# A graph kernel of three weighted hops and one gated convolution: sixteen indices in a load of SyncE, all five tiles of a shared group by SyncE, three buffers for Q's parts, the gate written to PSUM

### What does this kernel compute?

```python
h = relu(layernorm(x))
for _ in range(3):                                   # three hops
    h = segment_sum(h[src] * edge_weight[:, None], dst, 12500)
x = x + h
h = relu(layernorm(x))
z = concat([h[dst], h[src], edge_attr], -1)          # the convolution
msg = sigmoid(z @ Wf + bf) * softplus(z @ Ws + bs)
agg = segment_sum(msg, dst, 12500)
return x + relu((agg + h) @ Wm + bm)
```

### Which lines change?

`ROWS_IN_LOAD` goes from 8 to 16 and `BY_SYNC` from 4 to 5, so that SyncE fetches shared groups whole; it waits for `slot_free` and no longer for an index that ScalarE copied, and GpSimd has no part in shared groups. Q's parts get a third buffer, and the first one-hot matrices of the convolution are made between the batches. In the convolution the softplus term is taken before the gate's argument, the gate's exponential is written to PSUM, and TensorE waits for the messages before it overwrites z.

```diff
--- before.py
+++ after.py
-BY_SYNC = 4
-ROWS_IN_LOAD = 8
+BY_SYNC = GROUP
+ROWS_IN_LOAD = 16
+PARTS = 3
...
+    EVERY = STRETCH * GROUPS_IN_BODY + 1
+    FIRST_SHARED = (LEAD + STRETCH) * GROUPS_IN_BODY
...
         parts_out = [a.bitcast(BF16).rearrange("p (m n c) -> p m n c", m=BATCH, n=3)
-                     for a in (first_dst[:, BP:BP + 3 * BP // 2], scratch[:, 0:3 * BP // 2])]
+                     for a in (first_dst[:, BP:BP + 3 * BP // 2], scratch[:, 0:3 * BP // 2],
+                               scratch[:, 3 * BP // 2:3 * BP])]
         Q_WIN = 2 * GROUP * 3 * F2 // 2
-        rest = [w[:, Q_WIN:Q_WIN + BP].rearrange("p (m c) -> p m c", m=BATCH), batch_of(scratch, 2)]
+        rest = [w[:, Q_WIN:Q_WIN + BP].rearrange("p (m c) -> p m c", m=BATCH),
+                pick[:, 3:5, :, :].rearrange("p q j c -> p (q j c)")[:, 0:BP].rearrange("p (m c) -> p m c", m=BATCH)]
...
-                with sp.Fori(0, SHARED // 2) as i:
+                for s in range(2):
+                    fetch_rows(s, s)
+                with sp.Fori(1, SHARED // 2) as i:
                     for s in range(2):
-                        sp.wait_ge(shared_idx_ready, hop * SHARED + i * 2 + (s + 1))
+                        sp.wait_ge(slot_free, hop * TILES + i * (2 * EVERY * GROUP)
+                                   + (((s - 2) * EVERY + FIRST_SHARED + 1) * GROUP + CREDIT))
                         sp.sem_inc(sync_passed, 1)
                         fetch_rows(i * 2 + s, s)
...
+
+            def load_rows(g, s):
+                sp.dma_start(rows[:, s, :], rel_rows[:, bass.ds(g * G1, G1)].to_broadcast([P, G1])).then_inc(rows_loaded[s], 16)
+
+            load_rows(0, 0)
+            load_rows(1, 1)
             for b in range(RBATCH):
                 sp.wait_ge(q_kept, b + (CREDIT + 1))
-                sp.dma_start(rank_v[:, b * BATCH:(b + 1) * BATCH, :, :], parts_out[b % 2]).then_inc(q_stored[b % 2], 16)
-            for n in range(2):
-                sp.wait_ge(q_stored[n], 16 * (CREDIT + len(range(n, RBATCH, 2))))
-
-
-            def load_rows(g, s):
-                sp.dma_start(rows[:, s, :], rel_rows[:, bass.ds(g * G1, G1)].to_broadcast([P, G1])).then_inc(rows_loaded[s], 16)
-
-            load_rows(0, 0)
-            load_rows(1, 1)
...
-                def shared_group(k, s, last):
-                    pool.wait_ge(shared_idx_ready, hop * SHARED + k + 1)
-                    pool.sem_inc(pool_passed, 1)
-                    gather(shared_rows[:, s, BY_SYNC, :], h_table, idx_shared[:, s:s + 1], shared_gathered[s])
-
-                hop_order(pool, lambda r, k, end, last: gather_round(hop, r, k), shared_group)
+                hop_order(pool, lambda r, k, end, last: gather_round(hop, r, k), lambda k, s, last: None)
...
-                    if j < BY_SYNC:
-                        act.wait_ge(sync_rows[s][j], hop * (SHARED // 2 * 16 * P) + (k - s) * (8 * P) + 16 * P)
-                    else:
-                        act.wait_ge(shared_gathered[s], hop * (SHARED // 2 * 16) + (k - s) * 8 + 16)
+                    act.wait_ge(sync_rows[s][j], hop * (SHARED // 2 * 16 * P) + (k - s) * (8 * P) + 16 * P)
                     nc.scalar.activation(msg[:, SLOTS - 1, j, 0:FEAT], shared_rows[:, s, j, :], ACT.Copy,
                                          scale=w[:, bass.ds(t + j, 1)]).then_inc(slot_free, 1)
-                nc.scalar.copy(idx_shared[:, s:s + 1], src[:, bass.ds(t + (2 * GROUP + BY_SYNC), 1)]).then_inc(shared_idx_ready, 1)
...
+            nc.scalar.preload_act_table_set("natural_log_exp_and_others")
+
+            def first_part(b):
                 act.wait_ge(q_done, b + 1)
-                act.wait_ge(q_stored[s], (b - s) * 8 + 16 * CREDIT)
-                nc.scalar.copy(parts_out[s][:, :, 0, :], ps_b[s]).then_inc(part0_made, 1)
-
-            def second_part(b, s):
+                act.wait_ge(q_stored[b % PARTS], b // PARTS * 16 + 16 * CREDIT)
+                if b == 2:
+                    act.wait_ge(p_stored[0], 16 * (CREDIT + NBATCH // 2))
+                nc.scalar.copy(parts_out[b % PARTS][:, :, 0, :], ps_b[b % 2]).then_inc(part0_made, 1)
+
+            def second_part(b):
                 act.wait_ge(rest_made, b + 1)
-                nc.scalar.copy(parts_out[s][:, :, 1, :], rest[s]).then_inc(part1_made, 1)
+                nc.scalar.copy(parts_out[b % PARTS][:, :, 1, :], rest[b % 2]).then_inc(part1_made, 1)
...
-            def gate_of(g):
+            def gate_of(g, z):
+                act.wait_ge(soft_ready, g + 1)
                 act.wait_ge(gate_arg, g + 1)
-                nc.scalar.activation(lg[:, :, 0:FEAT], lg[:, :, 0:FEAT], ACT.Exp).then_inc(gate_ready, 1)
+                nc.scalar.activation(z[:, :, 0:FEAT], lg[:, :, 0:FEAT], ACT.Exp).then_inc(gate_ready, 1)
...
-                pe.wait_ge(z_read, g + (CREDIT - 1))
+                pe.wait_ge(msg_ready, g + (CREDIT - 1))
...
+                if b >= 2:
+                    dve.wait_ge(q_kept, b + (CREDIT - 1))
                 dve.wait_ge(part0_made, b + 1)
-                v.tensor_tensor(rest[b % 2], ps_b[b % 2], parts_out[b % 2][:, :, 0, :], ALU.subtract).then_inc(rest_made, 1)
+                v.tensor_tensor(rest[b % 2], ps_b[b % 2], parts_out[b % PARTS][:, :, 0, :], ALU.subtract).then_inc(rest_made, 1)
 
             def third_part(b):
                 dve.wait_ge(part1_made, b + 1)
-                s = b % 2
-                v.tensor_tensor(parts_out[s][:, :, 2, :], rest[s], parts_out[s][:, :, 1, :], ALU.subtract).then_inc(q_kept, 1)
+                out_at = parts_out[b % PARTS]
+                v.tensor_tensor(out_at[:, :, 2, :], rest[b % 2], out_at[:, :, 1, :], ALU.subtract).then_inc(q_kept, 1)
+
+            def turn_pick(g, s, loads):
+
+                dve.wait_ge(rows_loaded[s], loads * 16)
+                dve.wait_ge(z_done, g + (CREDIT - 1))
+                v.tensor_scalar(pick_t[:, s, :, :].rearrange("p j c -> p (j c)"), rows[:, s, :], part[:, 0:1], None,
+                                ALU.is_equal).then_inc(pick_t_ready, 1)
 
             for b in range(RBATCH + 1):
                 if b < RBATCH:
                     take_rest(b)
                 if b:
                     third_part(b - 1)
-            for n in range(2):
-                dve.wait_ge(q_stored[n], 16 * (CREDIT + len(range(n, RBATCH, 2))))
-                dve.wait_ge(p_stored[n], 16 * (CREDIT + NBATCH // 2))
+                if b == 1:
+                    step(v.tensor_copy(iota_conv, iota[:, :]))
+                if b in (2, 3, 4):
+                    make_picks(b - 2, b - 2, iota_conv)
+                if b in (5, 6):
+                    dve.wait_ge(p_stored[1], 16 * (CREDIT + NBATCH // 2))
+                    turn_pick(b - 5, b - 5, 1)
+            for n in range(PARTS):
+                dve.wait_ge(q_stored[n], 16 * (CREDIT + len(range(n, RBATCH, PARTS))))
             dve.wait_ge(acc_cleared, RBATCH)
...
+                v.scalar_tensor_tensor(out=lg[:, :, FEAT:F2], in0=z[:, :, FEAT:F2], scalar=0.0, in1=lg[:, :, FEAT:F2],
+                                       op0=ALU.max, op1=ALU.add).then_inc(soft_ready, 1)
                 v.scalar_tensor_tensor(out=lg[:, :, 0:FEAT], in0=z[:, :, 0:FEAT], scalar=0.0, in1=lg[:, :, 0:FEAT],
                                        op0=ALU.min, op1=ALU.subtract).then_inc(gate_arg, 1)
-                v.scalar_tensor_tensor(out=lg[:, :, FEAT:F2], in0=z[:, :, FEAT:F2], scalar=0.0, in1=lg[:, :, FEAT:F2],
-                                       op0=ALU.max, op1=ALU.add).then_inc(soft_ready, 1)
-
-            def messages(g, s):
+
+            def messages(g, s, z):
                 dve.wait_ge(gate_ready, g + 1)
                 dve.wait_ge(soft_ready, g + 1)
-                dve.sem_inc(z_read, 1)
-                v.tensor_tensor(msg[:, s, :, 0:FEAT], lg[:, :, 0:FEAT], lg[:, :, FEAT:F2], ALU.mult).then_inc(msg_ready, 1)
-
-            def turn_pick(g, s, loads):
-
-                dve.wait_ge(rows_loaded[s], loads * 16)
-                dve.wait_ge(z_done, g + (CREDIT - 1))
-                v.tensor_scalar(pick_t[:, s, :, :].rearrange("p j c -> p (j c)"), rows[:, s, :], part[:, 0:1], None,
-                                ALU.is_equal).then_inc(pick_t_ready, 1)
+                v.tensor_tensor(msg[:, s, :, 0:FEAT], z[:, :, 0:FEAT], lg[:, :, FEAT:F2], ALU.mult).then_inc(msg_ready, 1)
...
-            step(v.tensor_copy(iota_conv, iota[:, :]))
-            for g in range(3):
-                make_picks(g, g, iota_conv)
-            turn_pick(0, 0, 1)
-            turn_pick(1, 1, 1)
```

More of the change, by code:

```diff
@@ L107, in build @@
         idx = sb("idx", [P, BODY], I32)
-        idx_shared = sb("idx_shared", [P, 2], I32)
         msg = sb("msg", [P, SLOTS, GROUP, FEAT + 1])
@@ L154, in build @@
         e, lg = in_group[:, 2], in_group[:, 3]
-        pick_t = scratch[:, 4 * G1:5 * G1].bitcast(BF16).rearrange("p (s j c) -> p s j c", s=2, j=GROUP)
```

(46 more changed lines are left out.)

### Where does the old version spend its time?

The page is one execution under the profiler, slowest core; times in us unless marked ns, Lnnn a source line. Parts: engine busy times, 40 slices in busy tenths (PEclk is TensorE's granted clock), DMA queues, the critical chain, the costliest instruction groups (busy, mean ns, idle before and its releaser), DMA issues.

```text
span 16137.4 us, 296426 instructions
## 1 busy us (share of the span) xinstructions
PE 9517.2 (59%) x42864; PEld 5538.2 (34%) x42864; DVE 7363.3 (46%) x18759; ACT 5536.8 (34%) x16754; POOL 11864.3 (74%) x12629
## 2 busy tenths in 40 slices
PE   4555555555555555555555555555557677767777
PEld 2222222223222222222322222222246566656666
DVE  4333333333333333333333333333347777777776
ACT  2333333333333333333333333333334444444443
POOL 6777777776777777777677777777737777777776
PEclk5555555555555555555555555555558888888888
DMA  2111111111111111111111111111126666666664
GB/s 59 27 27 27 27 27 27 27 27 30 27 27 27 27 27 27 27 27 27 30 27 27 27 27 27 27 27 27 27 63 174 168 169 169 169 169 169 169 170 130
DMA packets 1095510, 1024.02 MB, mean 63 GB/s; under 512 B 367088, under 2 KB 876176, under 8 KB 1094270
## 3 DMA queue, kind: packets, MB, share of 16 engines
q0 software_dynamic: 396224, 508.91, 16.2%
q1 hardware_dynamic: 698242, 505.22, 11.3%
q10 hardware_dynamic: 416, 4.43, 0.1%
HBM read 983.81 MB, written 33.60 MB: 63 GB/s over the span
## 4 chain that ended last, share of the span: by engine, by line
POOL 66%; issue 24%; DMA 3%; DVE 2%; POOLq 2%; PE 2%; DVEq 0%; ACT 0%; ACTq 0%; SPq 0%
POOL gathered L470 66%; DMA gathered<-src_table,idx 1%; DMA gathered<-h_table,idx 1%; PE psum L803 1%; POOLq L474 1%; POOLq L475 1%; DVE psum L1160 1%; DVE acc L1039 0%; POOLq L319 0%; POOLq L476 0%; DMA dst_by_rank<-first_dst 0%; DVEq L1026 0%; DMA xs<-x 0%; PE psum L827 0%; PE psum L836 0%
## 5 line engine op out<-in xcount | busy, mean ns | idle before, releaser
L470 POOL DMA_INDIRECT gathered<-h_table,idx x9225 | 8766.2, 950 | 2914.8 <-issue 2844.8
L780 PE MATMUL psum<-pick,msg 128*65 128x128 f32 x18750 | 6335.8, 443 | 5309.7 <-ACT msg L593 5068.1
L1039 DVE TENSOR_TENSOR acc<-acc,psum 65x128 f32 (+1 forms) x12500 | 3529.1, 282 | 6405.8 <-PE psum L780 5062.5
L593 ACT ACTIVATE msg<-gathered,w 128x64 f32<-128x64 f32 x9225 | 3208.7, 348 | 7872.4 <-DMA gathered<-h_table,idx 7868.8
L780 PEld LDWEIGHTS psum<-pick,msg 128*65 128x65 f32 x18750 | 2777.1, 209 | 8868.0 <-issue 7078.5
L470 POOL DMA_INDIRECT gathered<-src_table,idx x3125 | 2992.2, 957 | 1125.9 <-issue 990.2
L1021 DVE TENSOR_TENSOR pick<-psum,rel 128x640 f32<-128x640 f32 x2500 | 2056.5, 823 | 1320.6 <-issue 1319.2
L872 PE MATMUL psum<-w,scratch 128*128 128x128 bf16 x9375 | 1206.7, 246 | 1132.4 <-DVEq L1175 1090.0
L874 PE MATMUL psum<-w_edge,attr 128*128 128x128 f32 x6250 | 1645.7, 351 | 0.0
L872 PEld LDWEIGHTS psum<-w,scratch 128*128 128x128 bf16 x9375 | 863.1, 112 | 1345.4 <-DVEq L1175 1221.5
L874 PEld LDWEIGHTS psum<-w_edge,attr 128*128 128x128 f32 x6250 | 1165.2, 232 | 0.0
(11 more groups left out here) (135 smaller groups left out, 2131.1 us busy)
## 6 DMA issues: line engine op xcount, KB each, us to landing
w<-dst_by_rank SPq DMA_DIRECT2D x3125, 96.0 KB
gathered<-h_table SPq DMA_DIRECT2D x15360, 0.2 KB
gathered<-h_table,idx POOLq DMA_INDIRECT x9225
first_dst<-rel_rows SPq DMA_DIRECT2D x625, 160.0 KB
gathered<-src_table,idx POOLq DMA_INDIRECT x3125
attr<-attr_t SPq DMA_DIRECT2D x625, 80.0 KB
h_table<-h SPq DMA_DIRECT2D x42, 224.0 KB
src_table<-scratch SPq DMA_DIRECT2D x14, 448.0 KB, 3.0
```

Of the source, the lines that this page charges most:

```text
L470: pool.indirect_dma_start(out=out_ap, out_offset=None, in_=table, in_offset=bass.IndirectOffsetOnAxis(ap=index, axis=0)).then_inc(done, 16)
L593: nc.scalar.activation(msg[:, q % SLOTS, j, 0:FEAT], gathered[:, at, 0:FEAT], ACT.Copy, scale=w[:, bass.ds(t + j, 1)]).then_inc(slot_free, 1)
L780: pe.matmul(ps_sums[slot][0:FEAT + 1, j, :], msg[:, slot, j, :], pick[:, numbers, j, :], start=True, stop=True).then_inc(sums_ready, 1)
L1039: v.tensor_tensor(to, to, ps_sum[j][0:height], ALU.add).then_inc(sums_added, 1)
```

### How fast was the old version?

| | before |
|---|---|
| time, median of 3 runs | 16,136.76 us (16,131.61 to 16,137.65) |
| the profiled execution | 16,139.18 us |
| its span in the profile | 16,137.4 us |
| GpSimd (POOL) busy | 11,864.3 us, 74% |
| TensorE (PE) busy | 9,517.2 us, 59% |
| VectorE (DVE) busy | 7,363.3 us, 46% |
| ScalarE (ACT) busy | 5,536.8 us, 34% |
| chain that ended last | POOL 66%, issue 24%, DMA 3% |

### What did the forecast say?

The prediction took SyncE's fetching of shared groups, slowed by its index loads, to pace the hops instead of GpSimd's gathers. 16,137 + 690 (hops) - 40 (Q's stage) gave about 16,790 us, range 16,040 to 17,100 us.

### Faster or slower?

The edit cost 4.5% of the run time.

| | before | after |
|---|---|---|
| time, median of 4 runs | 16,137.2 us | 16,868.57 us (16,867.93 to 16,902.98) |
| ratio | | 1.0449, 95% interval 1.0436 to 1.0461 |
| the profiled execution, its span | 16,139.18 us, 16,137.4 us | 16,869.19 us, 16,867.4 us |
| first store of the new node table, hop 1, 2, 3 | 3,967.1, 7,924.8, 11,848.8 us | 4,286.2, 8,469.9, 12,653.6 us |
| GpSimd stands still in Q's stage | 79.03 us | 32.72 us |

The first store of each hop marks where its sums are done. The hops lose 319, 226 and 260 us, 805 us together. From the last of these stores to GpSimd's restart the new kernel needs 223.1 us instead of 267.9, 45 us less, and from there to the end 30 us less. 805 - 45 - 30 = 730 us, the difference of the two spans.

The account below looks back on a forecast made before the run.

Parts of the forecast that it names:

- at 0.2 us for each further value sixteen take 3.44 us: SyncE's index load in the hops: sixteen values take 3.44 us, a cycle 10.22 us, a group 409 us.
- 204 us a hop more, and some 285 us in the first: Hops: SyncE's ten groups take 4,088 us against 3,884 us of GpSimd's gathers; together +690 us.
- fifteen batches take 40 us less, all off GpSimd's stop: Q's stage: with three buffers two batches share the store's chain, 40 us off GpSimd's 79 us standstill.
- the gate in PSUM: nothing: Convolution: the gate in PSUM lies off the gathers' path and changes the time by nothing.
- The rival that the forecast named: Hops: sixteen values load at eight's price, a group takes 345 us, SyncE keeps up, 16,057 us; chance of faster 0.42.

Follow-up runs that it names:

- the hops put back: The kernel after with eight indices to a load and four of five shared tiles by SyncE, the fifth by GpSimd, as before: 16,094.87 us, ratio 0.9952.
- three buffers alone: The kernel before with three buffers for Q's parts and the first one-hot matrices made between the batches, gate in SBUF: 16,133.02 us, ratio 0.9968.
- each index used eight times: The kernel after, but SyncE loads sixteen indices once for each tile and fetches each of these rows eight times: 16,055.62 us in one run.

### Why was the prediction right, and where its reason was not?

**The main cause.** The kernel got slower because SyncE, which had slack in the hops, became the engine that paces them, and what put it there is the price of its index loads. Sixteen indices took 3.44 us to load. A cycle of load and sixteen rows took 10.27 us, a group of 640 rows 411 us, against an estimated 378 us of gathers by GpSimd between two groups (300 of 1.26 us). With only one load in eight left, and all row transfers kept, the kernel took 16,055.6 us, against 16,868.6 us for the whole change; with the indices moved by one word, so that a load takes 1.14 us, 16,086.6 us. Both of these ran on a chip on which the kernel before took 16,176.4 us; beside the whole change it took 16,137.2 us. So the chip, if anything, hides 39 us of these gains of 813 and 782 us.

**The step "at 0.2 us for each further value sixteen take 3.44 us": the number was met, its reason holds only by half.** The forecast took 0.2 us for a value as the price of any load. Its rows do not give that figure: ScalarE's two loads differ by 0.66 us for four values, 0.17 us each, and SyncE's by 1.32 us for three, 0.44 us each. That 0.20 us is the measured price off the boundary was in part luck. The row that contradicts a single price, SyncE's five values in 0.52 us, was left unexplained, and it was the hint. Those five begin on a 16-byte boundary, and their price is that of four values (0.30 us) and a single one; the shared indices begin 4 bytes before a boundary, where each value costs 0.20 us. ScalarE's seven values begin on a boundary too, and the shortest of their loads took 0.98 us, close to the 0.93 us of seven such values on SyncE; why twelve of those fourteen took 1.36 us is open. The forecast hit 3.44 us because the loads before and after share the same bad address. Under its rule the design could not have worked. With the indices moved by 4 bytes SyncE keeps up, and each hop is 11 or 12 us shorter than with the hops put back; but in the times the two are only 8 us apart (16,086.6 and 16,094.9 us), so that the fifth tile is worth moving is not shown there. The Trainium skill, page "Runtime: NRT & Kernel Launch", section "Instruction fetch mechanics", puts a register load from HBM at about 200 ns for each register, even in bulk. These loads are from SBUF: off the boundary the trace agrees, with 0.20 us for each value; on it sixteen values took 0.97 us, 0.06 us each, and there the measurement decides.

**The step "204 us a hop more, and some 285 us in the first": sound, a little too small.** Here SyncE's ten groups of a hop were set against GpSimd's gathers. Measured were 319, 226 and 260 us, 805 us where about 690 were forecast. The cycle took 10.27 us and not 10.22, which is 20 us a hop, and a little more in the first, where it took 10.29 us. The third hop lost more than the second because it had been 34 us shorter before, its gathers taking 944 ns in the median where the second hop's took 955.

**The step "fifteen batches take 40 us less, all off GpSimd's stop": right.** With a third buffer for Q's parts a batch took 3.36 us instead of 6.77, so ScalarE hardly waits for stores. GpSimd's stop fell from 79.0 to 32.7 us, and the stage became 45 us shorter. Half of a batch's 6.7 us, fifteen times over, would have been 50 us; the forecast does not say what it took off for its 40. With the three buffers and the first one-hot matrices made between the batches, and nothing else of the change, the kernel took 16,133.0 us, 43 us less than the kernel before on that chip (0.9968 of its time, 0.9958 to 0.9979).

**The step "the gate in PSUM: nothing": it missed.** From GpSimd's restart behind Q's stage to the end the kernel was 30 us shorter after the change, and 28 us of that are the convolution's gathers: 2,963.8 instead of 2,992.2 us, 948 instead of 957 ns in the mean, at the same median of 944 ns. Fewer of them are long. Over 20 ns above the median lay 217 of 3,125 before and 125 after; so it is in all eight kernels that were profiled, 217 and 292 with the gate in SBUF, 80 to 125 with it in PSUM. The forecast looked at the chain of waits only, where the gate is indeed off the path; it asked nothing of the duration of what is on it. As for the times, with the hops put back the kernel took 16,094.9 us with the gate in PSUM and 16,133.0 us without it, and all four runs of the first are shorter than all eight of the second. The size of the gain is less sure than its sign: executions differ by such amounts without it, by 24 us in hops of the same code and by 28 us in the last stage, and the intervals overlap (0.9935 to 0.9969 and 0.9958 to 0.9979 of the time before). Nor is it shown that writing to PSUM does it. The order of the two terms and what TensorE waits for changed together with it, and how any of these would reach GpSimd's gathers was not tried.

**The sum.** 16,790 us was forecast and 16,868.6 us measured, 79 us more: some 115 us too little for the hops, less the 5 and 30 us that were gained on top behind them. The rival that the forecast named, a load of sixteen values no dearer than one of eight (1.84 us), did not come about in the change, but with the indices one word further on the load took 1.14 us.

### What carries over to other kernels?

Place what SyncE loads from SBUF into registers at a multiple of 16 bytes, and load multiples of four values: off the boundary each value cost 0.20 us here, on it each further four 0.22 us. Other engines were not tried with both addresses. Before work is moved to an engine with slack, work out its whole cycle against the period of the engine that sets the pace: here 341 us of 378 us was taken, and a quarter more rows did not fit until the load's price fell. And when one row contradicts the rule that you draw from the others, find what sets it apart; here it was the address.

### What did the runs show of the hardware?

- Register loads from SBUF on SyncE: four values on a 16-byte boundary 0.30 us, eight 0.53 us, sixteen 0.97 us; off it 0.87, 1.67 and 3.27 us, the same from 4 and 8 bytes behind a boundary and 4 bytes before it. Seven values on the boundary (0.93 us) cost more than eight. In the hops, where other engines are at work, sixteen took 1.14 and 3.44 us, 0.17 us more than alone. What adds that is open; it is not that the address comes from a register, as the loads of a hop's first groups, at fixed addresses, took 1.23 and 3.53 us.
- Of the register loads added at SyncE's end whose values nothing used, none is in the trace; those whose values a transfer used are all there.
- The median of GpSimd's gathers differs between hops of one execution, at the same work: 952, 955 and 944 ns in the three hops of the kernel before. Over 3,075 gathers 11 ns are 34 us, nearly as much as taking away 30 gathers (38 us) is worth. Between executions it drifts too: over the three hops it is 951 or 952 ns in six executions, 954 and 955 ns in two.
- The last stage, from the convolution's last gather to the end, took 108 to 110 us in four executions in which TensorE's granted clock was 0.87 there, and 136 us in two in which it was 0.50, the lower of its two levels (1.2 GHz): one with the gate in SBUF (three buffers alone), one with it in PSUM (each index used eight times). What decides between them is open, and 28 us are as much as the smaller steps of the change are worth.
